# Slot tables of a sparse expert layer: the picks of a group stored in pairs

## The chip, the cores and the metric

The kernel runs on one core of one Trainium2 chip. The metric is the device time of one launch in microseconds; lower is better. Before the change it is 2354.38 us, the median of three runs (2351.8 to 2354.66).

## The reference

The program computes one block over 6250 nodes of width 256: a layer norm, then a graph convolution over 100,000 edges and a linear attention with 8 heads, both added to the input, and then a second layer norm and a mixture of 8 experts with the two best experts per token. The part that matters here is the last one:

```
logits = xt @ Wr + br
probs = softmax(logits);  top_p, top_idx = top_k(probs, 2)
weights = top_p / top_p.sum(-1)
y[e] = gelu((xn * ln_g[e] + ln_b[e]) @ W1[e] + b1[e]) @ W2[e] + b2[e]      # H = 1024
out = sum over the two picks of weights * y[top_idx]
```

The kernel doesn't compute all eight experts for all tokens. It sorts the 12,500 picks (two a token) by expert into slots, and computes only those.

## The kernel before

The work runs in stages on one core. First come the features of the nodes, the keys and values of the attention, and the sorting of the edges. Then the sums over the edges are built in chunks beside the attention (L1487 to L1518). Then the second layer norm and the router run (L960 to L1060 on VectorE, L1300 to L1331 on ScalarE, L1520 to L1559 on TensorE). Last comes the expert stage: 105 tiles (ST) of 128 slots, each with a transpose of its gathered tokens (L1587), a first product of 32 matmuls (L1599) and a second of 16 (L1608).

The changed code stands between router and experts. Each pick already has a slot number; it is wanted the other way round: which pick stands in each slot. A token lies on a partition, its tile of 128 tokens is a column, so there are 2 x 49 = 98 columns of picks (PICKS), taken in 7 groups of 14 (PC). For a group, VectorE (`slot_digits`, L1048) compares two digits of each slot number with a list of digits (`pc_digits`):

- `pc_at`: place in the tile, 128 digits for 14 columns, 1792 elements of bf16;
- `pc_tile`: number of the tile, 105 digits for 14 columns, 1470 elements;
- `pc_tokens`, first half: `pc_tile` times the number of the column, 1470 elements.

ScalarE (L1331) writes the second half of `pc_tokens`: `pc_tile` times the partition's number plus one, also 1470 elements. TensorE (L1568) then does one matmul per column: `pc_at` of that column is the stationary operand (128 x 128), `pc_tokens` of that column the moving one (128 x 210), and all 98 add up in one PSUM tile `B[5]`. The tables of a group are stored with the digit outside and the 14 columns inside, so that one column's operand takes every 14th bf16 element.

Each table has two buffers (`s`). Group g of VectorE waits until TensorE has finished group g - 2 (semaphore `pc_used`), and so does ScalarE. TensorE's group g waits for VectorE (`pc_ready`) and ScalarE (`pc_rows`). `pc_digits` is written once, ahead of the groups (L1042), from a row of f32 digits.

After the last matmul a closing one (L1570) releases VectorE, which turns `B[5]` into the token, pick and row of each slot (L1069 to L1081). POOL then gathers the tokens of the first tiles (L550), TensorE transposes them (L1587), and the expert stage starts. SP's queue has loaded the first four expert weights (L423) as soon as the expert numbers of the tiles are known, ahead of this; behind them, in the same queue, it stores the gates (L428) and the node sums (L431, L432) once the gates are there. POOL's first scatter of results waits for those sums. The program order on each engine is written by hand; no planner is involved. Operations made by helpers appear in the profile under the helper's line: `tt` is L587, `ts` is L590, `cp` on ScalarE is L1163. `Chain.link` is an operation followed by a wait for it.

Of the kernel before, what the change touches and what calls it, by code (L numbers as in the profile page):

```python
# [14 lines left out]
F32, BF16, I32, I16 = mybir.dt.float32, mybir.dt.bfloat16, mybir.dt.int32, mybir.dt.int16  # L15
ALU = mybir.AluOpType
# [3 lines left out]
P = 128  # L20
# [43 lines left out]
ST = (N_NODES * TOPK - E) // P + E  # L64
# [4 lines left out]
PC = 14  # L69
# [40 lines left out]
def when(eng, tick, sem, value):  # L110

    if not isinstance(value, int):
        eng.wait_ge(sem, value)
        eng.sem_inc(tick, 1)
    elif value > 0:
        eng.wait_ge(sem, value)
# [13 lines left out]
def gps_layer(nc, x, src, dst, src_rest, dst_rest, gnn_w, wq, bq, wkv, bkv, wo, bo,  # L133
              wr, br, ln_gT, ln_bT, w1, b1, w2, b2, out):
    ctx = ExitStack()
    with ctx:
        def sb(name, words, dt=F32):
            return ctx.enter_context(nc.sbuf_tensor(name, [P, words], dt))

        def sem(name):  # L140
            return ctx.enter_context(nc.semaphore(name))
# [14 lines left out]
        W1A = sb("W1A", E * KD * H)  # L156
# [4 lines left out]
        BIG = sb("BIG", 5650)  # L161
        S1, S2 = KD * NT * P, NT * D

        def piece(area, at, n, dt=F32):

            words = n if dt in (F32, I32) else (n + 1) // 2
            ap = area[:, at:at + words]
            return ap if dt == F32 else ap.bitcast(dt)

        def grid(area, at, a, b, dt=F32):  # L170
            return piece(area, at, a * b, dt).rearrange("p (a b) -> p a b", b=b)

        ident, iota, tri, ones = (CONST[:, k * P:(k + 1) * P] for k in range(4))
# [77 lines left out]
        NE = NT * E  # L251
        R0 = KD * H * 4 + E * D
# [7 lines left out]
        exp_tot, exp_tiles, exp_base, slot_e, exp_i = (piece(BIG, 4592 + 16 * k, E) for k in range(5))  # L260
        expI = piece(BIG, 4680, E, I32)

        pc_digits = grid(BIG, 0, P, PC, BF16)
        pc_at = [grid(BIG, 896 * (1 + s), P, PC, BF16) for s in range(2)]
        pc_tile = [grid(BIG, 2688 + 736 * s, ST, PC, BF16) for s in range(2)]
        pc_tokens = [grid(W1A, R0 + 8 * NE + 1472 * s, 2 * ST, PC, BF16) for s in range(2)]
        slotI, digitI = piece(BIG, 4900, PICKS, I32), piece(BIG, 5000, PICKS, I32)
        slot_at, slot_tile, pick_col = (piece(BIG, 5100 + 50 * k, PICKS, BF16) for k in range(3))
        row_1, dump_pick = piece(BIG, 5250, 1), piece(BIG, 5252, 1)
# [22 lines left out]
        B = [ctx.enter_context(nc.psum_tensor(f"B{k}", [P, 512], F32)) for k in range(8)]  # L292
# [36 lines left out]
        res_ready, pc_rows = sem("res_ready"), sem("pc_rows")  # L329
# [253 lines left out]
        def _(dve):  # L583
            ch = Chain(dve, dve_steps)

            def tt(o, a, b, op):
                return dve.tensor_tensor(o, a, b, op)  # L587

            def ts(o, a, s1, op0, s2=None, op1=ALU.bypass):
                return dve.tensor_scalar(o, a, s1, s2, op0, op1)  # L590
# [134 lines left out]
            def sort_within(levels, at):  # L725
                for m in levels:
                    opposed_blocks(m, keys[at], keys[1 - at])
                    at = 1 - at
                    at = clean(m - 1, at)
                return at  # L730

            def clean(bits, at):
                for k in reversed(range(bits)):
                    half_cleaner(1 << k, keys[at], keys[1 - at])
                    at = 1 - at
                return at

            def compare_lanes(k, at, sign):

                assert at == SWAP_FROM[k]  # L740
                dve.sem_inc(swap_ready, 1)
                onehots(k, k % 2)
                for there in (swap_in, swap_in_2):
                    dve.wait_ge(there, 16 * sum(P // (2 * a) for a in SWAPS[0:k + 1]))
                dve.scalar_tensor_tensor(out=keys[1 - at], in0=swapped, scalar=-1.0, in1=keys[at], op0=ALU.mult, op1=ALU.min)
                dve.drain()
                if sign is not None:
                    ts(keys[1 - at], keys[1 - at], sign, ALU.mult)
                    dve.drain()
                return 1 - at  # L750

            ch.link(dve.tensor_copy(B[7][:, 0:P], iota))
            at = sort_within(range(1, 5), 0)
# [15 lines left out]
            at = sort_within(range(5, 11), at)  # L769
            at = compare_lanes(0, at, sg0)  # L770
            at = clean(10, at)
            at = compare_lanes(1, at, sg01)
            at = compare_lanes(2, at, None)
            at = clean(10, at)
# [59 lines left out]
            for k in range(2):  # L834
                n = min(512, CHUNKS - 512 * k)
# [4 lines left out]
            for k in range(2):  # L840
                n = min(512, CHUNKS - 512 * k)
# [197 lines left out]
            ch.sync()  # L1039
            dve.sem_inc(zero_ready, 1)  # L1040
            ch.add(ts(digitI, slotI, P - 1, ALU.bitwise_and))
            ch.add(dve.tensor_copy(pc_digits, iota.unsqueeze(2).to_broadcast([P, P, PC])))  # L1042
            ch.sync()
            ch.link(dve.tensor_copy(slot_at, digitI))
            ch.link(ts(digitI, slotI, 7, ALU.logical_shift_right))
# [1 line left out]

            def slot_digits(g, s):  # L1048
                def cols(a, rows):
                    return a[:, bass.ds(g * PC, PC)].unsqueeze(1).to_broadcast([P, rows, PC])  # L1050
                when(dve, tk_v, pc_used, g - 1)
                tt(pc_at[s], pc_digits, cols(slot_at, P), ALU.is_equal)
                tt(pc_tile[s], pc_digits[:, 0:ST, :], cols(slot_tile, ST), ALU.is_equal)
                dve.drain()
                dve.sem_inc(pc_ready, 1)
                tt(pc_tokens[s][:, 0:ST, :], pc_tile[s], cols(pick_col, ST), ALU.mult)
                dve.drain()
                dve.sem_inc(pc_ready, 1)

            for g in range(PICKS // PC):  # L1060
                slot_digits(g, g % 2)
# [97 lines left out]
        def _(act):  # L1159
            ch = Chain(act, act_steps)  # L1160

            def cp(o, i, fn=ACT.Copy, **kw):
                return nc.scalar.activation(o, i, fn, **kw)  # L1163
# [157 lines left out]
            for t in range(NT):  # L1321
                last = cp(acc[:, t, :], acc[:, t, :], scale=dinv[:, t:t + 1])
# [4 lines left out]
            for g in range(PICKS // PC):  # L1327
                act.wait_ge(pc_ready, 2 * g + 1)
                if g >= 2:
                    act.wait_ge(pc_used, g - 1)  # L1330
                cp(pc_tokens[g % 2][:, ST:2 * ST, :], pc_tile[g % 2], scale=row_1).then_inc(pc_rows, 1)  # L1331
            act.wait_ge(lnb_in, 48)
            act.wait_ge(slot_e_in, 16)

# [19 lines left out]
        def _(pe):  # L1354
            mm = nc.tensor.matmul
# [208 lines left out]
            for g in range(PICKS // PC):  # L1564
                pe.wait_ge(pc_ready, 2 * g + 2)
                pe.wait_ge(pc_rows, g + 1)
                for c in range(PC):
                    last = mm(B[5][:, 0:2 * ST], pc_at[g % 2][:, :, c], pc_tokens[g % 2][:, :, c], start=False, stop=False)  # L1568
                last.then_inc(pc_used, 1)
            mm(B[5][:, 0:2 * ST], zero_row[:, 0:P], zero_row[:, 0:2 * ST], start=False, stop=True).then_inc(tokens_ps, 1)  # L1570
            pe.wait_ge(gates_ready, 1)
            for c, gate in enumerate((gate0, gate1)):
                last = nc.tensor.transpose(B[6][0:NT, c * P:(c + 1) * P], gate, ident)
# [52 lines left out]
            for e in range(E):  # L1626
                last = mm(B[5][:, 2 * e:2 * e + 2], reached[:, e, :], ones_2, start=True, stop=True)
# [36 lines left out]
```

## Time and profile before

| | us |
|---|---|
| median of three runs | 2354.38 |
| the profiled execution, its own time | 2348.26 |
| its span, first to last instruction | 2346.5 |
| TensorE busy | 2108.1 (90%) |
| VectorE busy | 1202.5 (51%) |
| ScalarE busy | 1169.5 (50%) |
| POOL busy | 1372.0 (58%) |
| mean granted clock of TensorE | 0.969 |

PE is TensorE's matmul, PEld its load of weights, DVE VectorE, ACT ScalarE, SP the engine whose queue issues most transfers. The granted clock is a share of 2.4 GHz. "Busy" for a matmul is the time that one is in flight; matmuls follow each other before the one ahead has ended, so the spacing of a series is shorter than the duration of one. A busy share over the whole span says little about the change, which touches some 40 us of it; what happens in that stretch is read from the timeline.

### The profile page before, as it was taken

Reading aid. Unit: us, or ns where it says so; the run is one execution under the profiler, and the core shown is the slowest. Engines: PE = TensorE matmul, PEld = TensorE weight load, DVE = VectorE, ACT = ScalarE, POOL = GpSimd, SP = SyncE. Lnnn points to the kernel's source line nnn. Section 1 sums busy time; section 2 is a strip of 40 time slices with the busy share of each in tenths; the row PEclk is TensorE's granted clock in tenths of the full one; section 3 lists DMA queues with packets and bytes.
Section 4 is the critical chain, followed back from the end, with each engine's and each line's share of the span. In section 5 each row is a group of like instructions: output and inputs, shape, how many; then the busy total and the mean of one; then the engine's idle time right before and its main releaser. Section 6 shows DMA issues by size and latency. Waiting matters only on the chain.

```text
span 2346.5 us, 50732 instructions
## 1 busy us (share of the span) xinstructions
PE 2108.1 (90%) x11974; PEld 1685.1 (72%) x11975; DVE 1202.5 (51%) x2118; ACT 1169.5 (50%) x2858; POOL 1372.0 (58%) x1398
## 2 busy tenths in 40 slices
PE   3999986889998989999999987589999999999997
PEld 2677665766666666666666664249999999999997
DVE  7988985666656566665666566552222222222221
ACT  6564444666666666666666665722222222333222
POOL 4707765777777777777777772014444444444443
PEclk9999988999999999999999999769999999999999
DMA  4010015333333333333333343656666666666663
GB/s 155 0 28 4 5 38 164 105 105 105 105 105 105 105 105 105 105 105 105 105 105 105 105 125 95 208 195 191 182 181 183 180 180 179 180 181 180 183 184 70
DMA packets 135356, 290.31 MB, mean 124 GB/s; under 512 B 28452, under 2 KB 76768, under 8 KB 135171
## 3 DMA queue, kind: packets, MB, share of 16 engines
q0 software_dynamic: 68736, 140.65, 24.2%
q1 hardware_dynamic: 66563, 149.00, 19.4%
q8 instruction: 24, 0.39, 0.1%
q14 instruction: 33, 0.27, 0.0%
HBM read 253.61 MB, written 34.37 MB: 123 GB/s over the span
## 4 chain that ended last, share of the span: by engine, by line
PE 50%; DVEq 13%; issue 11%; POOL 11%; DVE 10%; DMA 2%; ACT 1%; ACTq 0%; POOLq 0%; SPq 0%
PE B L1599 16%; PE B L1608 15%; PE B L1495 13%; POOL BIG L541 6%; POOL edge_rows L528 5%; DVEq L891 4%; DVE ACC L587 4%; DVEq L883 2%; DVEq L723 2%; PE B L1568 2%; DVEq L890 1%; ACT BIG L1163 1%; DVE BIG L587 1%; DVE W2A L587 1%; PE B L1587 1%
## 5 line engine op out<-in xcount | busy, mean ns | idle before, releaser
L541 POOL DMA_INDIRECT BIG<-table,W2A x848 | 801.7, 945 | 276.3 <-issue 226.3
L587 DVE TENSOR_TENSOR ACC<-ACC,B 128x512 f32 x848 | 582.9, 687 | 393.0 <-PE B L1495 275.2
L1163 ACT ACTIVATE BIG<-B,SMALL 128x128 f32<-128x128 f32 (+1 forms) x889 | 250.4, 386 | 530.6 <-PE B L1599 530.6
L1495 PE MATMUL B<-BIG,W2A 128*128 128x256 f32 x1696 | 416.4, 389 | 72.6 <-DVE ACC L587 50.1
L1495 PE MATMUL B<-BIG 128*128 128x256 f32 x1696 | 414.5, 389 | 38.7 <-DVE ACC L587 17.0
L1495 PEld LDWEIGHTS B<-BIG,W2A 128*128 128x128 f32 x1696 | 292.0, 189 | 174.2 <-issue 144.7
L1495 PEld LDWEIGHTS B<-BIG 128*128 128x128 f32 x1696 | 299.7, 190 | 145.2 <-issue 103.9
L1599 PEld LDWEIGHTS B<-BIG,W1A 128*128 128x128 f32 x3360 | 393.6, 193 | 9.3 <-DVE BIG L590 2.6
L1599 PE MATMUL B<-BIG,W1A 128*128 128x128 f32 x3360 | 394.5, 276 | 3.0 <-DVE BIG L590 3.0
L1608 PE MATMUL B<-W2A,BIG 128*128 x1680 | 381.9, 381 | 1.9 <-issue 1.1
L561 POOL DMA_INDIRECT out_dram<-BIG,SMALL x105 | 169.9, 1618 | 342.5 <-DVE BIG L590 324.9
L1608 PEld LDWEIGHTS B<-W2A,BIG 128*128 128x128 f32 x1680 | 312.2, 191 | 40.9 <-issue 2.5
L1163 ACT ACTIVATE W2A<-W2A 128x256 f32<-128x256 f32 x424 | 180.8, 496 | 195.8 <-PE B L1495 195.8
L1163 ACT ACTIVATE BIG<-W2A 128x256 f32<-128x256 f32 x424 | 180.8, 497 | 171.9 <-PE B L1495 171.9
L590 DVE TENSOR_SCALAR BIG<-B,SMALL 128x128 f32<-128x128 f32 x210 | 76.5, 406 | 286.3 <-PE B L1587 284.9
L587 DVE TENSOR_TENSOR BIG<-B,W1A 128x256 f32<-128x256 f32 x105 | 44.6, 425 | 270.0 <-PE B L1608 269.7
L528 POOL DMA_INDIRECT edge_rows<-BIG x128 | 123.4, 964 | 60.8 <-issue 41.4
L587 DVE TENSOR_TENSOR W1A<-W2A,B 128x2048 bf16<-128x2048 f32 (+1 forms) x98 | 151.6, 1620 | 13.0 <-PE B L1420 12.5
L550 POOL DMA_INDIRECT BIG<-token_x,SMALL x53 | 50.5, 952 | 147.4 <-DVEq L1078 131.6
L1163 ACT ACTIVATE BIG<-B 128x256 f32<-128x256 f32 (+1 forms) x172 | 65.2, 408 | 140.7 <-PE B L1378 108.0
L1163 ACT ACTIVATE BIG<-BIG,CONST 128x1024 f32<-128x1024 f32 x106 | 121.9, 1150 | 7.8
L1163 ACT ACTIVATE W2A<-W2A,CONST 128x1024 f32<-128x1024 f32 x106 | 121.8, 1149 | 7.8
(250 smaller groups left out, 1935.0 us busy)
## 6 DMA issues: line engine op xcount, KB each, us to landing
W1A<-in_w SPq DMA_DIRECT2D x105, 1024.0 KB, 6.7
BIG<-table,W2A POOLq DMA_INDIRECT x848
W2A<-in_w SPq DMA_DIRECT2D x1, 8192.0 KB, 26.8
token_x<-BIG SPq DMA_DIRECT2D x24, 256.0 KB, 2.1
out_dram<-ACC SPq DMA_DIRECT2D x1, 6144.0 KB
W2A<-in_x SPq DMA_DIRECT2D x1, 3584.0 KB, 12.9
table<-ACC SPq DMA_DIRECT2D x2, 1792.0 KB, 9.5
W2A<-in_x SPq DMA_DIRECT2D x1, 2560.0 KB
```

Source lines behind the costliest of these rows:

```text
L528: pool.indirect_dma_start(edge_rows, bass.IndirectOffsetOnAxis(ap=row_all[:, r:r + 1], axis=0), keysI[0][:, ROW * r:ROW * (r + 1)], None). ...
L541: pool.indirect_dma_start(G[h][:, u, :], None, table, bass.IndirectOffsetOnAxis(ap=dst_T[:, c:c + 1], axis=0)).then_inc(gath[h][u // 2], 16)
L550: pool.indirect_dma_start(x_in[t % 4], None, token_x, bass.IndirectOffsetOnAxis(ap=slot_token[:, t:t + 1], axis=0)).then_inc(xs_in[t % 4], 16)
L561: pool.indirect_dma_start(out, bass.IndirectOffsetOnAxis(ap=slot_row[:, t:t + 1], axis=0), y_out[t % 2], None, compute_op=ALU.add).then_in ...
L587: return dve.tensor_tensor(o, a, b, op)
L590: return dve.tensor_scalar(o, a, s1, s2, op0, op1)
L723: dve.drain()
L891: dve.drain()
L1163: return nc.scalar.activation(o, i, fn, **kw)
L1495: last = mm(B[u][:, k * D:(k + 1) * D], OH[h % 2][:, u, k * P:(k + 1) * P], G[h][:, u, :], start=True, stop=True)
L1599: last = mm(B[2 * s + c // 4][:, c % 4 * P:(c % 4 + 1) * P], w1_buf[s4][:, k, c * P:(c + 1) * P], x_inT[s][:, k, :], start=k == 0, stop=k ...
L1608: last = mm(B[7][:, 0:D], hidT[s][:, k, :], W2A[:, bass.ds(e * (KH * D) + k * D, D)], start=k == 0, stop=k == KH - 1)
```

## The change

The 14 columns of a group are stored as 7 pairs. A table is now [pair][digit][2] in place of [digit][14]: within a pair, the two columns alternate, so one column's operand takes every second bf16 element. The list of digits that is compared with is stored with each digit twice ([128][2]) in place of 14 times, and is read again for each pair. The slot numbers compared with it are read as pairs, the same pair for every digit. Sizes of the tables, counts of instructions, waits and semaphores stay as they are.

```
-        pc_digits = grid(BIG, 0, P, PC, BF16)
-        pc_at = [grid(BIG, 896 * (1 + s), P, PC, BF16) for s in range(2)]
-        pc_tile = [grid(BIG, 2688 + 736 * s, ST, PC, BF16) for s in range(2)]
-        pc_tokens = [grid(W1A, R0 + 8 * NE + 1472 * s, 2 * ST, PC, BF16) for s in range(2)]
+        def pairs(area, at, c, n):
+            return piece(area, at, c * n, BF16).rearrange("p (c n two) -> p c n two", c=c // 2, two=2)
+
+        pc_digits = piece(BIG, 0, 2 * P, BF16).rearrange("p (n two) -> p n two", two=2)
+        pc_at = [pairs(BIG, 896 * (1 + s), PC, P) for s in range(2)]
+        pc_tile = [pairs(BIG, 2688 + 736 * s, PC, ST) for s in range(2)]
+        pc_tokens = [pairs(W1A, R0 + 8 * NE + 1472 * s, PC, 2 * ST) for s in range(2)]
...
-            ch.add(dve.tensor_copy(pc_digits, iota.unsqueeze(2).to_broadcast([P, P, PC])))
+            ch.add(dve.tensor_copy(pc_digits, iota.unsqueeze(2).to_broadcast([P, P, 2])))
...
             def slot_digits(g, s):
                 def cols(a, rows):
-                    return a[:, bass.ds(g * PC, PC)].unsqueeze(1).to_broadcast([P, rows, PC])
+                    two = a[:, g * PC:(g + 1) * PC].rearrange("p (c two) -> p c two", two=2)
+                    return two.unsqueeze(2).to_broadcast([P, PC // 2, rows, 2])
+
+                def digits(rows):
+                    return pc_digits[:, 0:rows, :].unsqueeze(1).to_broadcast([P, PC // 2, rows, 2])
                 when(dve, tk_v, pc_used, g - 1)
-                tt(pc_at[s], pc_digits, cols(slot_at, P), ALU.is_equal)
-                tt(pc_tile[s], pc_digits[:, 0:ST, :], cols(slot_tile, ST), ALU.is_equal)
+                tt(pc_at[s], digits(P), cols(slot_at, P), ALU.is_equal)
+                tt(pc_tile[s], digits(ST), cols(slot_tile, ST), ALU.is_equal)
                 dve.drain()
                 dve.sem_inc(pc_ready, 1)
-                tt(pc_tokens[s][:, 0:ST, :], pc_tile[s], cols(pick_col, ST), ALU.mult)
+                tt(pc_tokens[s][:, :, 0:ST, :], pc_tile[s], cols(pick_col, ST), ALU.mult)
...
-                cp(pc_tokens[g % 2][:, ST:2 * ST, :], pc_tile[g % 2], scale=row_1).then_inc(pc_rows, 1)
+                cp(pc_tokens[g % 2][:, :, ST:2 * ST, :], pc_tile[g % 2], scale=row_1).then_inc(pc_rows, 1)
...
-                    last = mm(B[5][:, 0:2 * ST], pc_at[g % 2][:, :, c], pc_tokens[g % 2][:, :, c], start=False, stop=False)
+                    last = mm(B[5][:, 0:2 * ST], pc_at[g % 2][:, c // 2, :, c % 2], pc_tokens[g % 2][:, c // 2, :, c % 2], start=False, stop=False)
```

## Rows read from the trace of the kernel before

**Rows 1.** The page's chain of waits: shares of the span by engine, by line.

```profile
PE 50%; DVEq 13%; issue 11%; POOL 11%; DVE 10%; DMA 2%; ACT 1%; ACTq 0%; POOLq 0%; SPq 0%
PE B L1599 16%; PE B L1608 15%; PE B L1495 13%; POOL BIG L541 6%; POOL edge_rows L528 5%; DVEq L891 4%; DVE ACC L587 4%; DVEq L883 2%; DVEq L723 2%; PE B L1568 2%; DVEq L890 1%; ACT BIG L1163 1%; DVE BIG L587 1%; DVE W2A L587 1%; PE B L1587 1%
```

**Rows 2.** Timeline of the slot tables: start us, duration us, instruction, idle before, releaser.

```profile
1513.10 1.08 DVE L1042 CAST BIG<-CONST 128x1792 bf16<-128x1792 f32 x1
...
1514.96 1.93 DVE L587 TENSOR_TENSOR BIG<-BIG 128x1792 bf16<-128x1792 bf16 x2
1516.95 1.52 ACT L1163 ACTIVATE W1A<-BIG 128x1470 bf16<-128x1470 bf16 x1 [6.93 <-DVEq L1054]
...
1518.05 1.93 DVE L587 TENSOR_TENSOR BIG<-BIG 128x1792 bf16<-128x1792 bf16 x2
...
1518.61 37.40 PE L1568 MATMUL B<-W1A,BIG 128*128 128x210 bf16 x98 [5.32 <-ACT W1A L1163]
...
1521.67 4.32 SPq L423 DMA_DIRECT2D W1A<-in_w  x4
...
1524.14 1.93 DVE L587 TENSOR_TENSOR BIG<-BIG 128x1792 bf16<-128x1792 bf16 x2 [3.12 <-PE B L1568]
...
1555.94 0.35 PE L1570 MATMUL B<-BIG 1*128 1x210 bf16 x1
```

**Rows 3.** Stretches: each engine's busy us, then TensorE's clock, DMA share, GB/s.

```profile
1490.00:1492.00 2.00, 0.00 (x0) 0.00 (x0) 1.90 (x4) 2.00 (x6) 0.00 (x0) 1.00 1.09 369
...
1494.00:1496.00 2.00, 0.00 (x0) 0.00 (x0) 1.86 (x5) 2.00 (x6) 0.00 (x0) 0.50 1.10 347
...
1519.00:1535.00 16.00, 16.00 (x44) 5.99 (x43) 7.83 (x10) 4.56 (x3) 0.00 (x0) 0.50 0.72 263
1535.00:1556.00 21.00, 21.00 (x57) 7.65 (x55) 9.20 (x12) 4.57 (x3) 0.00 (x0) 0.50 0.00 1
...
1568.00:1573.00 5.00, 4.03 (x35) 3.79 (x34) 2.87 (x13) 3.22 (x9) 0.72 (x1) 0.98 1.06 355
```

**Rows 4.** Groups by line and shape on TensorE: busy us, mean ns | idle before.

```profile
L1568 PE MATMUL B<-W1A,BIG 128*128 128x210 bf16 x98 | 37.4, 560 | 5.3 <-ACT W1A L1163 5.3
L1570 PE MATMUL B<-BIG 1*128 1x210 bf16 x1 | 0.4, 352 | 0.0
L1568 PEld LDWEIGHTS B<-W1A,BIG 128*128 128x128 bf16 x98 | 13.8, 142 | 28.4 <-issue 22.8 <-DVEq L1057 5.5
L1570 PEld LDWEIGHTS B<-BIG 1*128 1x128 bf16 x1 | 0.1, 100 | 0.7 <-issue 0.7
```

**Rows 5.** Groups by line and shape on VectorE.

```profile
L587 DVE TENSOR_TENSOR BIG<-BIG 128x1792 bf16<-128x1792 bf16 x7 | 7.6, 1093 | 12.7 <-PE B L1568 12.5
L587 DVE TENSOR_TENSOR W1A<-BIG 128x1470 bf16<-128x1470 bf16 x7 | 6.5, 925 | 0.8
L587 DVE TENSOR_TENSOR BIG<-BIG 128x1470 bf16<-128x1470 bf16 x7 | 6.4, 917 | 0.0
L587 DVE TENSOR_TENSOR W1A<-W2A,B 128x2048 bf16<-128x2048 bf16 x5 | 11.4, 2284 | 0.5
L587 DVE TENSOR_TENSOR W1A<-W1A,SMALL 128x392 f32<-128x392 f32 x3 | 1.7, 566 | 0.1
L590 DVE TENSOR_SCALAR BIG<-BIG 128x256 f32<-128x256 f32 x105 | 37.1, 353 | 51.0 <-issue 50.7
```

**Rows 6.** Timeline between the slot tables and the first product.

```profile
1559.03 0.94 POOL L550 DMA_INDIRECT BIG<-token_x,SMALL  x1 [131.59 <-DVEq L1078]
...
1563.63 6.01 PE L1599 MATMUL B<-BIG,W1A 128*128 128x128 f32 x32 [1.01 <-DVE BIG L590]
```

**Rows 7.** The chain of waits in the expert stage, one tile: start us, us, what.

```profile
1592.01 3.57 PE B L1599 x32
1595.58 0.22 PE B L1587 x2
1595.80 3.46 PE B L1608 x16
```

## The prediction

> **What bounds the kernel now.** I read the chain of waits first [rows 1]. TensorE owns half of it, but the changed code owns only the 2% written as L1568, some 37 us of 2346.5. So the question is local: how long the slot tables take, and whether the work behind them moves up with them. The timeline of that stretch [rows 2] answers the first part. Group 0 starts on VectorE at 1514.96 (call it t0): one comparison of 1792 elements, one of 1470, then the multiply of 1470. ScalarE scales the second table from 1516.95 for 1.52 us and TensorE begins at 1518.61, t0 + 3.65. From there 98 matmuls run without a gap until 1555.94, where L1570 begins: (1555.94 - 1518.61) / 98 = 0.381 us each, 5.33 us a group of 14. VectorE could go faster: group 1 starts 3.09 us after group 0 (1518.05), but group 2 starts only at 1524.14, released by TensorE, and the later ones alike. In this stage TensorE ends last, VectorE and ScalarE wait for it.
>
> Why 0.381 us? The stretches [rows 3] show the granted clock at 0.50, that is 1.2 GHz, all through it, and 210 columns at one a cycle of 1.2 GHz are 0.175 us. The same width, type and clock stands in the trace with packed operands [rows 4]: L1570, 210 bf16 columns, lasts 352 ns, where L1568 lasts 560. The 208 ns between them is what the long step costs: L1568 reads one element in 28 bytes. Taken off the spacing, 381 - 208 = 173 ns is left, which meets the 175 from the clock. The load of weights shows it too, 142 ns against 100, but it lies under the running matmul and costs nothing.
>
> **The change part by part.**
>
> *The 98 matmuls.* Same number and width, the step along columns falls from 28 to 4 bytes (7 pairs of a group stand apart, the two picks of a pair alternate). No row has a 4-byte step of bf16. Bounds: 0.175 us (packed) and 0.381 us (no help). I take 0.175, because a step of 4 bytes is how every f32 operand is read, and the f32 matmuls of the expert stage show no such surcharge: 16 of 256 columns in 3.46 us, 216 ns each [rows 7], at the full clock two cycles a column with 3 ns over. The load of weights stays hidden, since it would have to exceed 175 ns. The Trainium skill bears on this (SBUF — State Buffer, Door 1: The DMA port swizzle, the note on cachelines): SBUF is read at full bandwidth while successive accesses hit a 16-byte line at least twice, so bf16 may be stepped by up to 8 elements. By that rule 28 bytes pays and 4 bytes doesn't; by a flat reading of "non-contiguous" the other bound would hold. The rule raises the chance of the lower bound, and the 208 ns of [rows 4] agrees with its first half.
>
> *The three VectorE operations of a group.* Elements and bytes stay: 1792, 1470, 1470. They last 1093, 917 and 925 ns [rows 5], which is two elements a cycle of 0.96 GHz with some 155 ns fixed (1792 / 1.92 = 933). What changes is the shape of the broadcast operand: runs of 14 become runs of 2. Bounds: nothing, and the rate of one element a cycle of the nearest comparisons with a bf16 output, those of L641, which read one operand in f32 from PSUM and repeat single elements of the other: 2284 ns for 2048 [rows 5], 151 fixed. I take nothing, since a pair is still two adjacent elements on a 4-byte boundary, and since short runs cost nothing in f32: 392 elements with one operand repeated 8 times, in 566 ns [rows 5], is 158 + 408, no cycle over. So a group stays at 3.09 us on VectorE.
>
> *ScalarE.* 1470 elements in, the same out in 7 runs of 210: stays 1.52 us, costing nothing on the path between comparison and matmul beyond what it does now.
>
> *The digits table* (L1042) shrinks from 1792 to 256 elements. It lies on the path ahead of t0 [rows 2], 1084 ns. At the same rate 151 + 133 = 284 ns, gain 0.80; the other end is 353 ns of a 256-wide f32 operation [rows 5], gain 0.73. Taken: 0.80.
>
> *The new pace.* A group needs 14 x 0.175 = 2.45 us on TensorE, under VectorE's 3.09. One wait remains: buffers are two, so group g waits for the last matmul of g - 2. After t0 that is 3.65 + 13 x 0.175 + 0.35 + 0.02 = 6.30 us, against 2 x 3.09 = 6.18. So two groups take 6.30, and group 6 starts at t0 + 18.9. Its matmuls begin at + 3.65 and end 2.45 later: t0 + 25.0. Before it was 1555.94 - 1514.96 = 40.98. Gain 16.0, with the digits table 16.8 us.
>
> *What is late next.* VectorE, not TensorE, sets the pace, so each further ns there now costs. Behind the last matmul stands a plain chain: VectorE L590 to L1077, the gathers of POOL (1559.03), the first transpose, L1599 at 1563.63 [rows 6]. All of that starts from the tokens and moves up whole, if what it meets is there. The small gate operations of L1063 to L1065 follow VectorE's last group and finish under the last matmuls, as now. The first four weight loads start at 1521.67 [rows 2], which depends on the expert numbers and not on the slot tables; the transfers end before 1535 [rows 3], and the new gathers begin at 1559.03 - 16.8 = 1542.2. Seven us of slack, no collision. The 6 MB store from ACC is queued on SP behind the gates of the same chain and moves with it, as does the wait of the first scatter for it. The 105 tiles after that take 7.25 us each on TensorE (3.57 + 0.22 + 3.46) [rows 7] and don't depend on when they start. So nothing gives the gain back, but for the clock below.
>
> **The sum.** The profiled execution took 2348.26 us, span 2346.5. 2348.26 - 16.8 = 2331.5. The median of the runs shown is 6.1 us higher than that execution, and the gain doesn't depend on it: 2354.38 - 16.8 = 2337.6, 0.71% less.
>
> *The clock.* Now TensorE takes 457 cycles for 210 columns and the clock stays at 1.2 GHz for 37 us [rows 3]. In the new stage it would be streaming 2.45 of every 3.15 us without pauses in it. In the expert stage the clock rose to 0.98 from 1568 on, once L1599 had run densely for some 4 us [rows 3, 6]. If it rises here too, the reuse wait goes (0.4 us) and the last 14 matmuls take 1.3 in place of 2.45: gain 18.3. It should fall again in the 5 us without work ahead of the gathers' arrival, as it did between 1492 and 1494, in a stretch without matmuls [rows 3]; if not, L1599's first 32 matmuls, 6.01 us [rows 6] against 3.57 [rows 7], give up to 2.4 more. Gain up to 20.7.
>
> **Rivals.**
>
> *VectorE falls to one element a cycle.* For: nothing in the trace has runs of two, and L641 shows a bf16 comparison without the double rate. Against: the f32 rows above. Price: 1792 in 151 + 1867 = 2.02 us, 1470 in 1.68 twice, with the 0.15 between them 5.53 a group. Group 6 starts at t0 + 33.2, its matmuls 5.6 later (the multiply and ScalarE end late alike), end at + 41.3; less 0.8 this is 0.5 us faster than 40.98: no change, 2353.9. A value between is a page's: the Trainium skill (Vector Engine (DVE) Microarchitecture Reference, 5.2 Measured stream behaviour on trn2) states that a port keeps its rate only on runs of two adjacent 4-byte words, and a pair of picks is one word. By its 1.73 ns instead of 1.054 a tick a group would be some 4.7 us and the gain 6. The repeated f32 words of [rows 5] speak against it.
>
> *Each run of two costs VectorE more than two cycles.* This ends slower. A group has 896 + 735 + 735 = 2366 runs; the tie above is two cycles a run, and one cycle more is 2366 / 0.96 = 2.46 us a group, 17.2 in seven: 2371. It decides from just over two cycles. Against: today 23 more runs of 14 (128 against 105) leave 1093 - 917 = 176 ns, of which 322 elements explain 168.
>
> *TensorE's step of 4 bytes helps half or not at all.* At 0.381 only the digits table is won: 2353.6. At halfway, 0.278: 3.89 us a group on TensorE, 3.65 + 7 x 3.89 = 30.9, gain 10.9: 2343.5.
>
> **Chances.** The forecast with its clock variant 0.74, times 2333 to 2341 with the scatter of the runs (2351.8 to 2354.66). A partial gain on TensorE or VectorE, 4 to 13 us: 0.10. No change (either engine at its far bound): 0.10. Slower: 0.06. A measurement of this kernel tells 0.2%, 4.7 us, from nothing. So faster 0.84, same 0.10, slower 0.06. The range goes from 2332, a gain near 21 with scatter, to 2347, into the partial cases.
>
> **What would show it.** L1568: matmul about 352 ns, spacing 0.175, or 0.09 at the full clock. L587 with 1792 and 1470 elements unchanged at 1.09 and 0.92. The cast of L1042 at 0.28. VectorE's waits for L1568 down from 12.5 us [rows 5] to under 1. L1570 some 25 us after t0. The gap from L1570 to the first L1599 still 7.7 us. It is wrong if L587 shows 2.0 us for 1792, if L1568 keeps 0.38, or if L1570 comes early and the expert stage doesn't.

## The result, and the profile after

| | before | after |
|---|---|---|
| median, us | 2353.29 (5 runs) | 2331.77 (5 runs) |
| lowest to highest | 2348.5 to 2354.66 | 2330.14 to 2336.98 |
| profiled execution, its own time | 2348.26 | 2330.74 |
| its span | 2346.5 | 2328.9 |

The changed kernel is 0.8% faster: ratio 0.9919, 95% interval 0.9908 to 0.9931. The forecast was 2337.6 us, a gain of 16.8; the medians differ by 21.5, the two profiled executions by 17.5.

In kernel after, the lines have moved: `tt` is L590, the matmuls of the slot tables are L1575, the closing one L1577, the first product L1606. Its timeline of the slot tables (start us, duration us, instruction, idle before and releaser) answers [rows 2]:

```profile
1513.54 0.28 DVE L1045 CAST BIG<-CONST 128x256 bf16<-128x256 f32 x1
...
1514.60 1.93 DVE L590 TENSOR_TENSOR BIG<-BIG 128x1792 bf16<-128x1792 bf16 x2
...
1517.69 1.93 DVE L590 TENSOR_TENSOR BIG<-BIG 128x1792 bf16<-128x1792 bf16 x2
...
1518.25 2.61 PE L1575 MATMUL B<-W1A,BIG 128*128 128x210 bf16 x14 [4.52 <-ACT W1A L1170]
...
1520.90 1.93 DVE L590 TENSOR_TENSOR BIG<-BIG 128x1792 bf16<-128x1792 bf16 x2 [0.24 <-PE B L1575]
...
1537.03 1.50 PE L1575 MATMUL B<-W1A,BIG 128*128 128x210 bf16 x14 [1.60 <-ACT W1A L1170]
...
1538.46 0.26 PE L1577 MATMUL B<-BIG 1*128 1x210 bf16 x1
...
1546.10 6.45 PE L1606 MATMUL B<-BIG,W1A 128*128 128x128 f32 x32 [1.01 <-DVE BIG L593]
```

The 98 matmuls are no longer one block of 37.40 us. They come in bursts of 14 that last 2.61 us, with TensorE waiting for ScalarE between them. Within a burst a matmul of 352 ns leaves (2.61 - 0.35) / 13 = 0.174 us of spacing. VectorE starts a group every 3.1 us and waits 0.24 us for a buffer before groups 2 and 4, while the clock is low. From the first comparison (1514.60) to the closing matmul (1538.46) the stage takes 23.86 us; before it took 40.98.

The groups by line and shape show that VectorE paid nothing for the pairs; compare [rows 5]:

```profile
L590 DVE TENSOR_TENSOR BIG<-BIG 128x1792 bf16<-128x1792 bf16 x7 | 7.6, 1092 | 1.0 <-PE B L1575 0.5
L590 DVE TENSOR_TENSOR W1A<-BIG 128x1470 bf16<-128x1470 bf16 x7 | 6.5, 926 | 0.8
L590 DVE TENSOR_TENSOR BIG<-BIG 128x1470 bf16<-128x1470 bf16 x7 | 6.4, 917 | 0.0
```

The stretches of kernel after (columns as in [rows 3]) show TensorE's clock:

```profile
1518.00:1530.00 12.00, 10.18 (x56) 7.58 (x56) 10.93 (x12) 5.48 (x5) 0.00 (x0) 0.50 0.67 241
1530.00:1539.00 9.00, 5.30 (x47) 4.13 (x45) 6.97 (x11) 3.75 (x3) 0.00 (x0) 0.94 0.36 148
...
1546.00:1551.00 5.00, 4.90 (x23) 4.90 (x24) 0.04 (x1) 0.00 (x0) 3.78 (x5) 0.50 1.06 361
```

It rose to 2.4 GHz in the fifth group and was back at 1.2 GHz when the expert stage began.

The account of the two profiled executions closes. The stage gave 40.98 - 23.86 = 17.12 us. The shorter list of digits gave 0.80 ahead of it, but this execution's router ended 0.44 us later (its last transposes began at 1488.99, before at 1488.55). From the closing matmul to the end of the span it is 790.56 us before and 790.44 after, 0.12. Sum 17.6, the difference of the spans.

### The profile page after: what moved, and what is told of

Read it like the earlier page. It is cut to its first block, busy times and chain, and to the rows that moved or that the text cites. A ratio compares the mean times of both kernels' runs of the same rounds, so it can differ in the third digit from the quotient of the medians.

```text
span 2328.9 us, 50732 instructions
## 1 busy us (share of the span) xinstructions
PE 2086.0 (90%) x11974; PEld 1684.2 (72%) x11975; DVE 1201.4 (52%) x2118; ACT 1169.4 (50%) x2858; POOL 1372.6 (59%) x1398
## 4 chain that ended last, share of the span: by engine, by line
PE 49%; POOL 14%; issue 12%; DVEq 11%; DVE 10%; DMA 2%; ACT 1%; ACTq 0%; POOLq 0%; SPq 0%
PE B L1606 16%; PE B L1615 15%; PE B L1502 13%; POOL BIG L544 8%; POOL edge_rows L531 5%; DVE ACC L590 4%; DVEq L894 4%; DVEq L726 2%; DVEq L886 2%; DVE BIG L590 1%; ACT BIG L1170 1%; DVE W2A L590 1%; PE B L1475 1%; DVEq L893 1%; PE B L1594 1%
## 5 line engine op out<-in xcount | busy, mean ns | idle before, releaser
L590 DVE TENSOR_TENSOR ACC<-ACC,B 128x512 f32 x848 | 582.8, 687 | 393.2 <-PE B L1502 276.3
L1606 PEld LDWEIGHTS B<-BIG,W1A 128*128 128x128 f32 x3360 | 394.0, 193 | 9.0 <-DVE BIG L593 2.6
L1606 PE MATMUL B<-BIG,W1A 128*128 128x128 f32 x3360 | 395.0, 276 | 2.7 <-DVE BIG L593 2.7
L590 DVE TENSOR_TENSOR BIG<-B,W1A 128x256 f32<-128x256 f32 x105 | 44.6, 424 | 270.0 <-PE B L1615 269.7
L531 POOL DMA_INDIRECT edge_rows<-BIG x128 | 123.6, 966 | 60.7 <-issue 41.4
L590 DVE TENSOR_TENSOR W1A<-W2A,B 128x2048 bf16<-128x2048 f32 (+1 forms) x98 | 151.6, 1620 | 13.3 <-PE B L1427 12.8
```

Source lines behind the costliest of these rows:

```text
L531: pool.indirect_dma_start(edge_rows, bass.IndirectOffsetOnAxis(ap=row_all[:, r:r + 1], axis=0), keysI[0][:, ROW * r:ROW * (r + 1)], None). ...
L1606: last = mm(B[2 * s + c // 4][:, c % 4 * P:(c % 4 + 1) * P], w1_buf[s4][:, k, c * P:(c + 1) * P], x_inT[s][:, k, :], start=k == 0, stop=k ...
```

## The experiments

Each row stands beside runs of the kernel before on the same chip.

| run | median us (runs) | before us | ratio, 95% interval |
|---|---|---|---|
| changed kernel again | 2336.27 (4) | 2350.59 | 0.9943, 0.9927 to 0.9960 |
| changed kernel, third time | 2332.92 (6) | 2350.54 | 0.9923, 0.9911 to 0.9936 |
| stationary operand in pairs only | 2350.05 (10) | 2350.59 | 1.0001, 0.9990 to 1.0011 |
| moving operand in pairs only | 2335.63 (4) | 2350.59 | 0.9936, 0.9920 to 0.9953 |
| columns apart | 2349.95 (10) | 2350.59 | 0.9996, 0.9986 to 1.0005 |
| second multiply, after | 2345.69 (1) | 2348.92 | |
| second multiply, before | 2355.69 (1) | 2348.92 | |
| multiply on POOL | 2343.41 (1) | 2348.92 | |
| columns in sevens | 2352.41 (1) | 2350.54 | |
| filling, too much | 2341.49 (5) | 2350.54 | 0.9960, 0.9947 to 0.9973 |
| filling, cut to the gaps | 2329.39 (5) | 2350.43 | 0.9907, 0.9893 to 0.9921 |

Single runs scatter by some 6 us, so for those the stage is read from the trace: from the first comparison of 1792 elements to the closing matmul.

### The changed kernel again, twice

> The changed kernel itself, once more. Theory (the stage of the slot tables alone shrinks by 17.1 us, the rest is scatter between executions): 17 to 22 us under the kernel before, ratio 0.992, and in the trace again 23.9 us from the first comparison of 1792 elements to the closing matmul, with VectorE setting the pace of 3.1 us a group. Rival (something outside the stage has become faster too): the difference stays at 21 us or more, and the stretch behind the closing matmul is shorter than before by 3 us or more.

> The changed kernel once more, beside the one with the filling on the same chip. Theory: 17 us under before (ratio 0.9927), between the two earlier measurements; the stage 23.9 us again while its start lies anywhere between 1514 and 1522 us. Rival (the gain differs by chip): outside 14 to 21 us.

The medians lie 14.3 and 17.6 us under the kernel before, with 21.5 in the first measurement: 17.8 on the mean of three. The 14.3 misses the 17 to 22 that were expected. The stage took 1515.95 to 1539.82, 23.87 us, in the first of the two and 1520.91 to 1545.89, 24.98, in the second. From the closing matmul to the end it was 790.8 and 790.5 us. So behind the slot tables nothing differs, and the scatter has its place ahead of them: the first comparison began at 1514.60, 1515.95 and 1520.91 us in three executions of one kernel. What makes the earlier stages last 6 us longer in one execution was not tried; the change can't touch them. The 1.1 us by which the stage of the third execution is longer is the clock: its last three bursts lasted 2.61 us again, after two of 1.49.

### Which operand it was

```
# stationary only: pc_tile and pc_tokens as before, both lists of digits written
-        pc_at = [grid(BIG, 896 * (1 + s), P, PC, BF16) for s in range(2)]
+        pc_at = [pairs(BIG, 896 * (1 + s), PC, P) for s in range(2)]
-                    last = mm(B[5][:, 0:2 * ST], pc_at[g % 2][:, :, c], pc_tokens[g % 2][:, :, c], start=False, stop=False)
+                    last = mm(B[5][:, 0:2 * ST], pc_at[g % 2][:, c // 2, :, c % 2], pc_tokens[g % 2][:, :, c], start=False, stop=False)
# moving only: the same for pc_tile and pc_tokens, pc_at as before
```

> Only the stationary operand (pc_at) is stored in pairs; pc_tile and pc_tokens keep the step of 28 bytes, and both lists of digits are written. Theory (the step of the moving operand sets the spacing): the matmuls keep 560 ns and a spacing of 0.38 us, the load of weights falls from 142 to some 100 ns and nobody notices; the time is that of the kernel before, plus 0.3 us for the second list. Rival (the load of weights, or both together, sets the spacing): spacing under 0.3 us, the time 5 to 16 us under before.

> Only the moving operand (pc_tile, pc_tokens) is stored in pairs; pc_at keeps the step of 28 bytes, and both lists of digits are written. Theory: matmuls at 352 ns and a spacing of 0.175 us at the low clock, although the load of weights stays at 142 ns; 16 us under before, only the 0.8 us of the shorter list of digits missing. Rival (the load shows once matmuls are short): spacing 0.3 us or more, 8 us or less under before.

Groups by line of the kernel with the stationary operand in pairs:

```profile
L1580 PE MATMUL B<-W1A,BIG 128*128 128x210 bf16 x98 | 37.0, 556 | 5.5 <-ACT W1A L1175 5.5
L1580 PEld LDWEIGHTS B<-W1A,BIG 128*128 128x128 bf16 x98 | 12.3, 126 | 29.7 <-issue 24.0 <-DVEq L1069 5.8
```

and of the one with the moving operand in pairs:

```profile
L1580 PE MATMUL B<-W1A,BIG 128*128 128x210 bf16 x98 | 12.2, 281 | 13.6 <-ACT W1A L1175 13.6
...
L1580 PEld LDWEIGHTS B<-W1A,BIG 128*128 128x128 bf16 x98 | 10.6, 144 | 15.2 <-DVEq L1069 15.1
```

With the stationary operand alone the spacing stays at (1563.09 - 1526.12) / 98 = 0.377 us, the stage takes 40.63 us and the kernel's time is that of before. With the moving operand alone the stage takes 23.85 us, all of the gain but the digits, although the load keeps its 28-byte step and its 144 ns. The moving operand is the cause; the load of weights was hidden in either layout while the clock was low. The rivals fall. Two sizes came out otherwise than expected: the load with a packed pair fell only to 126 ns, not to some 100, and at the high clock a burst with the 28-byte load took 1.58 us, as against 1.49 in the changed kernel, which costs nothing here because VectorE sets the pace.

### What the pairs are for

```
-            return piece(area, at, c * n, BF16).rearrange("p (c n two) -> p c n two", c=c // 2, two=2)
+            return piece(area, at, c * n, BF16).rearrange("p (c n) -> p c n", c=c)
-                    return two.unsqueeze(2).to_broadcast([P, PC // 2, rows, 2])
+                    return a[:, g * PC:(g + 1) * PC].unsqueeze(2).to_broadcast([P, PC, rows])
```

> Each column of a table is stored by itself, packed, so both operands of the matmul step by one element, and the comparison reads a single element of the slot numbers again and again. Theory (pairs are there to keep VectorE at two elements a cycle): the comparison of 1792 elements takes 2.02 us and those of 1470 1.68, a group takes 5.5 us on VectorE, and the time is within 3 us of the kernel before although the matmuls are as fast as in pairs. Rival (VectorE keeps its rate with a repeated element): 1.09 us, and the time is that of the changed kernel.

Groups by line of this kernel:

```profile
L1574 PE MATMUL B<-W1A,BIG 128*128 128x210 bf16 x98 | 18.4, 380 | 23.9 <-DVEq L1063 23.9
L590 DVE TENSOR_TENSOR BIG<-BIG 128x1792 bf16<-128x1792 bf16 x7 | 14.2, 2025 | 0.7
...
L590 DVE TENSOR_TENSOR W1A<-BIG 128x1470 bf16<-128x1470 bf16 x7 | 11.9, 1693 | 0.8
L590 DVE TENSOR_TENSOR BIG<-BIG 128x1470 bf16<-128x1470 bf16 x7 | 11.8, 1682 | 0.0
```

TensorE now waits for VectorE (DVEq) 23.9 us. The matmuls are as fast as in pairs, and nothing is gained: the stage takes 1520.09 to 1561.51, 41.4 us, as against 41.3 worked out for the rival in which VectorE falls to one element a cycle. Pairs are the layout in which both engines keep their rate.

### Who sets the pace

```
                 tt(pc_tokens[s][:, :, 0:ST, :], pc_tile[s], cols(pick_col, ST), ALU.mult)
+                tt(pairs(W1A, R0, PC, ST), pc_tile[s], cols(pick_col, ST), ALU.mult)
```

> The changed kernel, with the multiply of 1470 elements written by VectorE once more in each group, into words that nothing reads. Theory (VectorE now sets the pace): each group takes 0.95 us longer, 4.05 in place of 3.1, and the stage from the first comparison to the closing matmul grows from 23.9 us by 6.7 to 30.6. Rival (the reuse of the two buffers, that is TensorE, sets the pace): the addition is hidden, under 1.5 us in all.

> The kernel before, with the same second multiply on VectorE in each group. Theory (TensorE sets the pace there, VectorE waits 2.35 us a group for it): hidden, but for the first group, whose tables are ready 0.3 us later; the stage goes from 41.0 to 41.3 us. Rival (VectorE's work lies on the path in both kernels): 41.0 + 6.7 = 47.7 us.

In the changed kernel the stage took 1523.16 to 1553.15, 30.0 us, 6.1 more. The period of a group grew to 3.92, by 0.83 rather than 0.95, because a second instruction right behind the first costs less than its 926 ns (two took 1.76 us). The rest is the clock, which stayed low (0.50 from 1525 to 1553), so the last burst took 2.63 us. In the kernel before, the same addition was hidden: 1522.13 to 1563.38, 41.25 us, where 41.3 was expected. VectorE set no pace before and sets it now.

### The multiply on POOL

```
+            for g in range(PICKS // PC):
+                pool.wait_ge(pc_ready, g + 1)
...
+                pool.tensor_tensor(pc_tokens[g % 2][:, :, 0:ST, :], pc_tile[g % 2], pick.to_broadcast([P, PC // 2, ST, 2]),
+                                   ALU.mult).then_inc(pc_mult, 1)
-                tt(pc_tokens[s][:, :, 0:ST, :], pc_tile[s], cols(pick_col, ST), ALU.mult)
```

> The changed kernel with the multiply that makes the first half of the tokens moved from VectorE to POOL, which otherwise waits in this stage. Theory (VectorE is the bound and POOL has room): VectorE needs 2.1 us a group, TensorE's 2.6 at the low clock paces the first groups, the stage takes 19 to 21.5 us in place of 23.9. Rival (POOL needs over 3.1 us for 1470 elements): POOL becomes the bound and the stage takes as long as before this move or longer, at 5 us each about 7 x 5 + 4 = 39 us.

Both expectations missed: the stage became longer, as the rival had it, but not for the rival's reason. Timeline of one group of this kernel:

```profile
1527.86 2.63 POOL L555 TENSOR_TENSOR W1A<-BIG 128x1470 bf16<-128x1470 bf16 x1 [1.89 <-DVEq L1069]
1528.70 3.58 DVE L598 TENSOR_TENSOR BIG<-BIG 128x1792 bf16<-128x1792 bf16 x2 [0.95 <-PE B L1580]
...
1530.55 2.63 PE L1580 MATMUL B<-W1A,BIG 128*128 128x210 bf16 x14 [1.89 <-POOL W1A L555]
...
1532.38 2.64 POOL L555 TENSOR_TENSOR W1A<-BIG 128x1470 bf16<-128x1470 bf16 x1 [1.89 <-DVEq L1069]
1533.22 3.58 DVE L598 TENSOR_TENSOR BIG<-BIG 128x1792 bf16<-128x1792 bf16 x2 [0.94 <-PE B L1580]
...
1545.97 2.63 POOL L555 TENSOR_TENSOR W1A<-BIG 128x1470 bf16<-128x1470 bf16 x1 [1.89 <-DVEq L1069]
1545.98 2.67 DVE L601 TENSOR_SCALAR SMALL<-SMALL 128x49 f32<-128x49 f32 x1
```

POOL took 2.63 us for 1470 elements, less than the 3.1 feared. But VectorE's two comparisons, 1.93 us when alone, took 3.58 while POOL was at work. The last two lines show how: an operation of VectorE on 49 elements, 0.19 us in kernel after, started just behind POOL's multiply and ended just after it, 2.67 us later. The comparisons fit this: they started at 1528.70, POOL ended at 1530.49, and 1.79 us later they were done. So here the two engines did not work side by side; VectorE's instruction stood until POOL's had ended. Only POOL's first multiply was longer, 3.50 us: it started while a comparison of VectorE was under way, and would fit a wait for that one's end. POOL's other six took 2.63 to 2.64 us, with VectorE waiting beside them. A buffer's round is now a chain, comparisons 3.6, POOL 2.7, matmuls 2.6: 9 us for two groups, 4.5 a group. The stage took 34.4 us, 10.5 longer. The multiply moved to POOL takes 0.93 us a group off VectorE and adds 1.65 to its comparisons.

### The cost of a step

```
+                mm(B[4][:, 0:2 * ST], lhs, rhs, start=True, stop=True)    # 14 times for each pair of steps, behind dense f32 matmuls
```

> The changed kernel with series of 14 matmuls behind the last tile, 210 bf16 columns each, at the full clock, with a moving operand whose step is 1, 2, 3, 4, 6, 8, 10, 14 or 28 elements, and a stationary one with step 1, or 14 for three of them. Its time is longer by the series, only the spacings are read. Theory (a step is free while at least two successive columns share 16 bytes): 0.09 us up to 4 elements, more from 8 on, and the same for 10, 14 and 28; a stationary step of 14 is hidden at a moving step of 14 and may show at 0.09. Rival (the surcharge grows with the step, without a threshold): a steady rise from 2 to 28. Of the 2.17 cycles a column that 28 bytes cost at 1.2 GHz: if it is a time of the memory, spacing stays near 0.38 us at 2.4 GHz; if it goes with TensorE's clock, it falls to 0.19.

The timeline behind the last tile of this kernel has each series of 14 between two of the dense ones (L1653):

```profile
2350.39 1.42 PE L1661 MATMUL B<-ACC 128*128 128x210 bf16 x14
2351.65 13.13 PE L1653 MATMUL B<-CONST 128*128 128x256 f32 x60
2364.62 1.49 PE L1665 MATMUL B<-ACC 128*128 128x210 bf16 x14
2365.95 13.13 PE L1653 MATMUL B<-CONST 128*128 128x256 f32 x60
...
2393.86 2.79 PE L1673 MATMUL B<-ACC 128*128 128x210 bf16 x14
2396.47 13.13 PE L1653 MATMUL B<-CONST 128*128 128x256 f32 x60
...
2426.30 5.35 PE L1681 MATMUL B<-ACC 128*128 128x210 bf16 x14
2431.47 13.13 PE L1653 MATMUL B<-CONST 128*128 128x256 f32 x60
2444.44 5.44 PE L1685 MATMUL B<-ACC 128*128 128x210 bf16 x14
2449.69 14.58 PE L1653 MATMUL B<-CONST 128*128 128x256 f32 x60
2464.11 5.42 PE L1689 MATMUL B<-ACC 128*128 128x210 bf16 x14
2469.35 14.82 PE L1653 MATMUL B<-CONST 128*128 128x256 f32 x60
2484.00 5.20 PE L1693 MATMUL B<-ACC 128*128 128x210 bf16 x14
2489.03 13.13 PE L1653 MATMUL B<-CONST 128*128 128x256 f32 x60
```

The spacing is the start of what follows less the start of the series, over 14:

| step of the moving operand, bytes | 2 | 4 | 6 | 8 | 12 | 16 | 20 | 28 | 56 |
|---|---|---|---|---|---|---|---|---|---|
| spacing at 2.4 GHz, us | 0.090 | 0.095 | 0.142 | 0.186 | 0.278 | 0.369 | 0.375 | 0.374 | 0.359 |

The expected threshold isn't there. From 4 to 16 bytes the spacing rises in proportion to the step, then it stays, but for 0.359 at 56 bytes, a little less, which nothing here explains. The rest fits one number: TensorE gets a new 16 bytes of a partition in some 1.77 ns (0.369 us / 210 = 1.76), so a column costs its share of that, or a whole one from 16 bytes on. And it is a time, not a count of cycles: 28 bytes cost 0.374 us at 2.4 GHz and 0.381 at 1.2. At 1.2 GHz a column takes 0.83 ns anyway, so by an estimate from these numbers steps up to 7 bytes would be covered; at 2.4 GHz, 4 bytes is just about the limit. A stationary step of 28 bytes beside a moving step of 2, 4 and 28 gave 0.090, 0.099 and 0.38 (the last read from the length of the series, since nothing follows it). The rule on cachelines that the prediction drew on (the Trainium skill, SBUF — State Buffer, Door 1: The DMA port swizzle) holds for a line of 16 bytes, but not for two hits being enough, nor for the step of 8 bf16 elements that the prediction took from it: at 8 bytes two successive columns share a line and the series costs twice the packed one, at 16 bytes four times.

### The columns in sevens

```
-        return ... .rearrange("p (c n two) -> p c n two", c=c // 2, two=2)
+        return ... .rearrange("p (c n two) -> p c n two", c=c // 7, two=7)
```

> The changed kernel with the columns stored in sevens in place of pairs: a step of 14 bytes. Theory (from the series of steps: TensorE gets one 16-byte line in 1.77 ns, so a step of s bytes under 16 costs s / 16 x 1.77 ns a column): spacing 210 x 14 / 16 x 1.77 = 0.325 us, a group 4.55 us, so TensorE sets the pace again and the stage takes 3.7 + 7 x 4.55 = 35.5 us, between 23.9 in pairs and 41.0 in fourteens. Rival (free while two successive columns share a line at times): near 0.18 us at the low clock. VectorE: odd runs of 7 may cost it the double rate, then a group takes 5.5 us there and that hides the difference; the spacing within a group still tells the theories apart.

The spacing was (1559.88 - 1527.65) / 98 = 0.329 us and the stage took 1523.76 to 1559.88, 36.1 us: the number from the series of steps carries over to the kernel, at the low clock. VectorE in this kernel:

```profile
L590 DVE TENSOR_TENSOR BIG<-BIG 128x1792 bf16<-128x1792 bf16 x7 | 8.6, 1226 | 7.1 <-PE B L1575 7.0
```

1226 ns for 1792 elements in 256 runs of 7 is 1025 cycles of 0.96 GHz and 158 ns fixed. That fits four cycles a run, the last with one element: an odd run wastes half a cycle's pair, and keeps the double rate otherwise.

### Filling TensorE's gaps

```
+            def warm(b, n):
+                for _ in range(n):
+                    mm(B[b][:, 0:2 * P], ident, CONST[:, 0:2 * P], start=True, stop=True)
...
             token_logits(NPAIR - 1)
+            warm(7, 20)                      # first attempt 40; then warm(4, 11) (22) ahead of the first gathered tile,
...                                           # warm(4, 2) (4) behind spare_ps, warm(4, 4) (none) behind second_product(0, 0)
```

> The changed kernel with dense f32 matmuls that nobody reads, where TensorE would stand idle: 40 of 256 columns between the router's last transposes and the ranks, 22 between the gates' transposes and the first gathered tile, 4 behind the small matmuls of the spare slots. Theory (the clock falls in these gaps and the work behind them pays): the ranks take 1.6 us in place of 3.0, all seven groups of the slot tables run at the full clock (0.4 us less of waits), the first tile's transpose and first product 4.0 in place of 7.1 us; 5 us under the changed kernel, 22 under before. Rival (the filling delays the real work, or the clock falls all the same): no difference from the changed kernel, or slower by up to the 4.8 us of the second filling.

The first attempt gained less than the changed kernel alone, 9 us under before. Its timeline shows the size wrong by two, since an f32 matmul of 256 columns is two in the trace, of 0.22 us each, and the clock right for the ranks and the first product:

```profile
1497.80 17.53 PE L1366 MATMUL B<-CONST 128*128 128x256 f32 x80
1515.17 0.82 PE L1570 MATMUL B<-W1A,CONST 128*128 128x392 f32 x2
...
1564.54 3.84 PE L1612 MATMUL B<-BIG,W1A 128*128 128x128 f32 x32 [1.01 <-DVE BIG L593]
```

The ranks stood queued behind 17.5 us of filling. But they and the first product (3.84 us, 6.45 without the filling) ran at the full clock. That all seven groups of the slot tables would do so was expected and missed: behind the ranks TensorE stood without work for 11.6 us, and the first two bursts took 2.61 us again.

> The changed kernel with the filling cut to the size of the gaps. In the run before, an f32 matmul of 256 columns turned out to be two of 0.216 us each, so 40 of them took 17.3 us for a gap of 9, and 22 took 9.5 for a gap of 5.3. Now 20, 11 and 2, and 4 more behind the first tile's second product. Theory (the clock falls in the gaps): ranks 1.6 us in place of 3.0, first transpose and product of the expert stage 4.2 in place of 7.1, of which VectorE's chain for the spare slots gives back about half; from the ranks to the closing matmul as before, and 3.5 to 4.5 us less than the changed kernel in all, some 21 us under before (ratio 0.991). Rival (the filling costs what it brings): ratio 0.9927 or more, as the changed kernel.

Timeline of the second attempt:

```profile
1491.67 8.90 PE L1366 MATMUL B<-CONST 128*128 128x256 f32 x40
1500.91 0.93 PE L1570 MATMUL B<-W1A,CONST 128*128 128x392 f32 x2 [0.34 <-DVEq L994]
...
1540.16 0.26 PE L1582 MATMUL B<-BIG 1*128 1x210 bf16 x1
...
1547.49 3.84 PE L1612 MATMUL B<-BIG,W1A 128*128 128x128 f32 x32 [1.01 <-DVE BIG L593]
```

It is the fastest version here: 2329.39 us, ratio 0.9907, 21.0 us under before. Its interval overlaps that of the changed kernel (0.9923, on another chip), so the step between the two is read from the traces. From the router's last transposes to the first comparison: 24.21 us (1491.09 to 1515.30), 25.61 in kernel after. From the closing matmul to the end: 788.4, against 790.4 to 790.8 in the three executions without filling. Together 3.5 us, of which one execution gives 1.0 back in the stage, 24.86 us long, where the clock fell again for the last two bursts.

## Why the prediction came out as it did

By its own steps:

- **The matmuls.** Forecast 0.175 us at the low clock, measured 0.174. The reason given was right as far as it went: what the 28-byte step cost in [rows 4] was gone. Its measured form is a time per 16 bytes. "A step of 4 bytes is how every f32 operand is read" gave the right answer, but was a weaker argument than it looked: those f32 matmuls take two cycles of 2.4 GHz a column, 0.83 ns, which is one cycle of 1.2 GHz. It says nothing of one column a cycle at 2.4 GHz, where the step of 4 bytes took 0.095 us and the packed one 0.090.
- **VectorE.** Forecast unchanged, measured 1092, 917 and 926 ns. The rival at one element a cycle was priced at no change; with single elements repeated it is what happens, 2025 ns and a stage of 41.4 us. The mechanism was real, only not for pairs. Both VectorE rivals for this layout fell, the one that ends slower too, and so did the value between them, some 4.7 us a group: a group stayed at 3.09.
- **The digits.** Forecast 284 ns, measured 0.28 us.
- **The new pace.** Two groups in 6.30 us, forecast and measured (1514.60 to 1520.90), while the clock was low. Doubling the multiply in both kernels showed that VectorE had become the bound.
- **The term that was mis-sized** is the stage's end: "group 6 starts at t0 + 18.9. Its matmuls begin at + 3.65 and end 2.45 later: t0 + 25.0". They ended at + 23.86. Group 6 started at 1533.38, + 18.78, and the last burst took 1.43 us to the closing matmul, since the clock had risen. The prediction had this as its variant, priced at 18.3 with 1.5 more for it, and chose the low clock for the sum; two of three executions end at the high one, the third at 24.98. Before, the clock stayed at 1.2 GHz through 37 us of work in which TensorE mostly waited for its operand (0.381 us a matmul, 0.175 of it for columns).
- **What is late next.** The chain behind the closing matmul moved up whole, 790.56 against 790.44 us. The clock did fall again before the gathers arrived, as said, and the first product took 6.45 us in place of 6.01, 0.4 that nobody had counted. The first weights were in place well before the first gather at 1541.46: from 1534 to 1537 the DMA engines' share was already 0.00.
- **The total.** 16.8 was forecast; 17.5 between the profiled executions, 17.8 as the mean of three comparisons of medians. The 21.5 of the first comparison lies 3 to 4 us beyond what any trace shows, and is scatter of the stages ahead of the change: the first comparison of 1792 elements began anywhere from 1514.6 to 1520.9 us in one and the same kernel.

## What to carry to other kernels

A matmul that lasts longer than its columns say, at a known clock, may be waiting for its moving operand: compare it with a packed one of the same width in the same trace, and lay the table out so that few 16-byte pieces are touched for a series of columns. Where the table's writer needs adjacent elements for its own rate, two adjacent columns are enough for VectorE, and cost TensorE nothing at 1.2 GHz and little at 2.4 (0.095 us against 0.090 packed). After such a change ask again who sets the pace: here the higher clock took another 43% off TensorE's bursts (1.49 us for 2.61), and VectorE still started its groups every 3.09 us, so little more than the end of the last burst was won.

## What the runs showed of the hardware that was not expected

- The price of the moving step is linear up to 16 bytes and a fixed time: 0.095, 0.186, 0.278, 0.369 us for 210 columns at 4, 8, 12, 16 bytes, and 0.374 at 2.4 GHz against 0.381 at 1.2 GHz for 28.
- Matmuls that wait for their operand don't always hold the clock. Behind the series at 20 and 28 bytes, 5.2 us long each, the same dense series that takes 13.13 us took 14.58 and 14.82, and behind the second the clock stood at 0.50 for 2471 to 2473. Behind those at 16 and 56 bytes, 5.2 and 5.0 us long, it took 13.13. What makes the difference was not tried. The 28-byte series and a stretch behind it:

```profile
2464.10:2469.30 5.20, 5.20 (x15) 1.71 (x14) 0.00 (x0) 0.00 (x0) 0.00 (x0) 1.00 0.00 0
...
2471.00:2473.00 2.00, 2.00 (x6) 1.56 (x6) 0.00 (x0) 0.00 (x0) 0.00 (x0) 0.50 0.00 0
```

- A bf16 multiply of two tensors on POOL and VectorE's work don't overlap here: an operation of VectorE on 49 elements took 2.67 us in place of 0.19 beside POOL's 2.63, and the two comparisons 3.58 in place of 1.93.
